# A four-stage image block with a mixture of experts: the value bias as a product, its eviction on ScalarE, wide nibble columns, new orders of the steps

### What does this kernel compute?

```python
# x: (8, 128, 32, 32); every stage adds to x, after a norm over the channels
x = x + window_attention(_ln_c(x), wq, wk, wv, wo)      # 8x8 windows, softmax(q k^T / sqrt(128)) v, then wo
x = x + nibble_adder(_ln_t(x), Wa, ba, Ws, bs)        # argmax of 16 columns > 0.5, three small layers, one-hot answer
x = x + channel_attention(_ln_c(x), w_offset, w_deform, b_deform)   # sigmoid gate of the mean per channel
x = x + experts(_ln_t(x), gate_w, w1, b1, w2, b2)     # 8 experts, top 2, capacity 1280, gelu
```

### What was edited?

Six edits. The seven loads for the folding go from SyncE's queue to ScalarE's, with a semaphore of their own, and TensorE waits for the folded constants and keys at their first use. The row `bvo_row` is split into three bf16 parts that add up to it (`bvo3`), and a bf16 product with ones puts it into PSUM ahead of the value products. ScalarE in place of VectorE evicts the value, by a plain copy. In the nibble stage, eight operations of 64 columns (one per tile, with a scale and a bias) become two over the whole image. The orders of TensorE, ScalarE and VectorE are new, and two steps of GpSimd's trade places. GpSimd clears the new tile of the split bias.

```diff
@@ -66,71 +66,70 @@
 
 ORDER = {
     "tensor": """
-        front.turn_x.0 front.turn_xn.0 attend.query.0 attend.v0.0 attend.scores.0 front.turn_x.1 attend.v1.0
-        attend.turn_p.0 attend.pv.0 front.turn_xn.1 attend.query.1 attend.v0.1 attend.scores.1 adder.turn_f.0
...
+        front.turn_x.0 front.turn_xn.0 attend.query.0 attend.v0.0 attend.scores.0 attend.v1.0 front.turn_x.1
+        attend.turn_p.0 attend.pv.0 front.turn_xn.1 attend.query.1 attend.v0.1 attend.scores.1 attend.v1.1
...
     "scalar": """
-        window.copy.0 front.turn_x.0 front.scale.0 front.turn_xn.0 attend.query.0 window.copy.1 attend.exp.0
...
+        window.copy.0 front.turn_x.0 front.scale.0 front.turn_xn.0 attend.query.0 window.copy.1 attend.v0.0 attend.v1.0
+        attend.exp.0 front.turn_x.1 attend.turn_p.0 front.scale.1 front.turn_xn.1 attend.query.1 attend.v0.1
...
     "vector": """
-        front.norm.0 attend.v0.0 attend.v1.0 attend.shift.0 attend.probs.0+front.norm.1 attend.add.0 nibble.norm.0
-        nibble.decode.0 attend.v0.1 attend.v1.1 attend.shift.1 adder.answer.0 gate.norm.0 attend.probs.1+front.norm.2
-        attend.add.1 nibble.norm.1 gate.offsets.0 nibble.decode.1 gate.value.0 gate.sigmoid.0 attend.v0.2
-        gate.add.0+attend.v1.2 attend.shift.2+dispatch.norm.0 attend.probs.2+adder.answer.1 gate.norm.1
...
+        front.norm.0 attend.shift.0 attend.probs.0+front.norm.1 attend.add.0 nibble.norm.0 nibble.decode.0
+        attend.shift.1 attend.probs.1+adder.answer.0 gate.norm.0 front.norm.2 attend.add.1 nibble.norm.1 gate.offsets.0
+        nibble.decode.1 gate.value.0 gate.sigmoid.0 gate.add.0 attend.shift.2 dispatch.norm.0 attend.probs.2
+        adder.answer.1 gate.norm.1 front.norm.3+attend.add.2 nibble.norm.2 dispatch.top2.0
...
     "gpsimd": """
...
-        scatter.second.1 dispatch.power.3 gate.power.4 front.power.6 nibble.power.5 scatter.first.2 scatter.second.2
+        scatter.second.1 dispatch.power.3 front.power.6 gate.power.4 nibble.power.5 scatter.first.2 scatter.second.2
...
         block = ctx.enter_context(nc.Block())
 
 
-        small_loads = [
+        fold_loads = [
             (wq[:], A["wq"]), (wk[:], A["wk"]), (wv[:], A["wv"]), (woT[:], A["woT"]),
             (bq[:], A["bq"]), (bv[:], A["bv"]),
             (bo_row[:], A["bo"].partition_broadcast(P)),
+        ]
+
+
+        small_loads = [
             (woff[:].rearrange("p k j -> p (k j)"), A["woff"].partition_broadcast(P)),
             (wdef[:], A["wdef"].partition_broadcast(P)),
             (bdef[:], A["bdef"].partition_broadcast(P)),
...
             pool.memset(vals[:], 1.0)
             pool.memset(feat[:], 0.0)
             pool.memset(ones_b[:], 1.0)
+            pool.memset(bvo3[:], 0.0)
             pool.memset(mean_w[:], 1.0 / PIX)
             pool.memset(cum[:], 0.0)
             pool.iota(ramp16[:].rearrange("p j n i -> p (j n) i"), pattern=[[0, 3 * TI], [-1, 16]], base=16,
@@ -621,6 +628,9 @@
 
         @block.scalar
         def _(act):
+
+            for dst, src in fold_loads:
+                act.dma_start(dst, src).then_inc(s["fold_in"], 16)
 
             def half(buf, h):
                 return buf[:, h * HALF:(h + 1) * HALF]
@@ -668,6 +678,12 @@
                     for h in range(2):
                         act.wait_ge(s["q_done"], 2 * b + h + 1)
                         act.activation(half(q_sb, h), fb[h][:], ACT.Identity, bias=bqk[:]).then_inc(s["q_saved"], 1)
+                elif step in ("v0", "v1"):
+                    h = int(step == "v1")
+                    used(act, "av_done", 2 * b)
+                    act.wait_ge(s["v_done"], 2 * b + h + 1)
+                    act.activation(v_sb[:, h * HT:(h + 1) * HT, :], fb[0][:].rearrange("p (t c) -> p t c", c=P), ACT.Copy
+                                   ).then_inc(s["v_saved"], 1)
                 elif step == "exp":
                     used(act, "p_turned", b)
                     used(act, "sums_done", b)
@@ -768,7 +784,7 @@
         @block.tensor
         def _(pe):
             def fold():
-                pe.wait_ge(s["small_in"], 16 * len(small_loads))
+                pe.wait_ge(s["fold_in"], 16 * len(fold_loads))
 
                 pe.matmul(gx[:, 0:P], wv[:], woT[:], start=True, stop=True)
 
@@ -783,8 +799,6 @@
                 for t in range(2):
                     last = pe.matmul(misc[:, t:t + 1], keyrow[:, t, :], ident[:, 0:1], start=True, stop=True)
                 last.then_inc(s["key_ps"], 1)
-                pe.wait_ge(s["folded"], 1)
-                pe.wait_ge(s["keys"], 1)
 
             pe.wait_ge(s["ident_ready"], 1)
 
@@ -811,6 +825,8 @@
             def attend(step, b):
                 xnT = xnTs[b % 2]
                 if step == "query":
+                    if b == 0:
+                        pe.wait_ge(s["folded"], 1)
                     for h in range(2):
                         used(pe, "t1_added", 2 * (b - 1) + h + 1)
                         pe.wait_ge(s["xnT_saved"], 2 * b + h + 1)
@@ -818,14 +834,19 @@
                         pe.matmul(fb[h][:], wqk[:], xnT[:, cols], start=True, stop=True).then_inc(s["q_done"], 1)
                 elif step in ("v0", "v1"):
                     h = int(step == "v1")
+                    if step == "v0" and b == 0:
+                        pe.wait_ge(s["bias_split"], 1)
+                        pe.wait_ge(s["keys"], 1)
                     if h == 0:
                         pe.wait_ge(s["q_saved"], 2 * b + 1)
                     else:
                         pe.wait_ge(s["v_saved"], 2 * b + 1)
+                    pe.matmul(fb[0][:], ones_b[0:PARTS * GROUP, :], bvo3[:].unsqueeze(1).to_broadcast([PARTS * GROUP, HT, P]),
+                              start=True, stop=False)
                     for t in range(HT):
                         j = h * HT + t
                         last = pe.matmul(fb[0][:, t * P:(t + 1) * P], xnT[:, j * P:(j + 1) * P], wov[:],
-                                         start=True, stop=True)
+                                         start=False, stop=(t == HT - 1))
                     last.then_inc(s["v_done"], 1)
                 elif step == "scores":
 
@@ -1029,11 +1050,21 @@
 
             def constants():
                 dve.wait_ge(s["fold_ps"], 1)
-                dve.wait_ge(s["small_in"], 16 * len(small_loads))
+                dve.wait_ge(s["fold_in"], 16 * len(fold_loads))
                 dve.tensor_copy(wov[:], gx[:, 0:P])
                 dve.tensor_copy(wqk[:], gx[:, 2 * P:3 * P])
                 dve.tensor_copy(bqk[:], gx[:, 3 * P:3 * P + 1])
-                dve.tensor_tensor(bvo_row[:], gx[:, P:2 * P], bo_row[:], ALU.add).then_inc(s["folded"], 1)
+                dve.wait_ge(s["pool_consts"], 1)
+                link(dve.tensor_tensor(bvo_row[:], gx[:, P:2 * P], bo_row[:], ALU.add))
+                dve.sem_inc(s["folded"], 1)
+                for q in range(PARTS):
+                    row = slice(q * GROUP, q * GROUP + 1)
+                    link(dve.tensor_copy(bvo_one[:], bvo_row[:]))
+                    if q < PARTS - 1:
+                        link(dve.tensor_tensor(bvo_left[:], bvo_row[:], bvo_one[:], ALU.subtract))
+                        link(dve.tensor_copy(bvo_row[:], bvo_left[:]))
+                    link(dve.tensor_copy(bvo3[row, :], bvo_one[row, :]))
+                dve.sem_inc(s["bias_split"], 1)
                 dve.wait_ge(s["key_ps"], 1)
                 link(dve.tensor_copy(keycol[:], misc[:, 0:2]))
 
@@ -1043,7 +1074,7 @@
                 last.then_inc(s["keys"], 1)
                 dve.wait_ge(s["keys"], 1)
 
-                dve.wait_ge(s["pool_consts"], 1)
+                dve.wait_ge(s["small_in"], 16 * len(small_loads))
                 for k in range(3):
                     link(dve.tensor_scalar(woff_sh[:, k, :], shift[:, 0, :], woff[:, k, 0:1], None, ALU.mult))
                     for j in (1, 2):
@@ -1098,14 +1129,7 @@
                         constants()
 
             def attend(step, b):
-                if step in ("v0", "v1"):
-                    h = int(step == "v1")
-                    used(dve, "av_done", 2 * b)
-                    dve.wait_ge(s["v_done"], 2 * b + h + 1)
-                    dve.tensor_tensor(v_sb[:, h * HT:(h + 1) * HT, :], fb[0][:].rearrange("p (t c) -> p t c", c=P),
-                                      bc(bvo_row[:].unsqueeze(1), [P, HT, P]), ALU.add).then_inc(s["v_saved"], 1)
-                    yield
-                elif step == "shift":
+                if step == "shift":
 
                     scores = fb[1][:].rearrange("p (j k) -> p j k", k=WT)
                     dve.wait_ge(s["scores_done"], b + 1)
@@ -1139,11 +1163,10 @@
                         split_weights()
                     m2 = m2s[b % 2]
                     wait_alone(dve, "shift_n", b + 1)
-                    for j in range(TI):
-                        last = dve.tensor_scalar(yn[:, j, :], T[:, b * TI + j, 0:64], brs[:, j:j + 1], bsh[:, j:j + 1],
```

(83 more changed lines are left out.)

### Where does the old version spend its time?

The page is one execution under the profiler, slowest core; times in us unless marked ns, Lnnn a source line. Parts: engine busy times, 40 slices in busy tenths (PEclk is TensorE's granted clock), DMA queues, the critical chain, the costliest instruction groups (busy, mean ns, idle before and its releaser), DMA issues.

```text
span 570.7 us, 9206 instructions
## 1 busy us (share of the span) xinstructions
PE 407.4 (71%) x2804; PEld 316.1 (55%) x2804; DVE 361.7 (63%) x1528; ACT 270.2 (47%) x594; POOL 282.8 (50%) x316
## 2 busy tenths in 40 slices
PE   3676777878768788787576412019999999999524
PEld 2553755756557477565445312016788877886423
DVE  2572889998896978989974713003243334349987
ACT  3534687787747668586555131005333433333102
POOL 6020212215767637867775777631555445555700
PEclk9976597696966867879675655559999999999958
DMA  4037690010189201101010000021313331259988
GB/s 136 3 118 301 225 416 35 27 39 6 54 323 401 72 1 40 40 21 49 19 35 8 11 9 9 1 95 53 111 53 117 119 121 61 96 197 415 352 314 342
DMA packets 28299, 69.10 MB, mean 121 GB/s; under 512 B 7097, under 2 KB 12299, under 8 KB 28256
## 3 DMA queue, kind: packets, MB, share of 16 engines
q1 hardware_dynamic: 21600, 57.90, 27.7%
q0 software_dynamic: 6656, 10.69, 5.6%
HBM read 31.51 MB, written 40.27 MB: 126 GB/s over the span
## 4 chain that ended last, share of the span: by engine, by line
PE 38%; DVE 20%; POOL 12%; issue 12%; ACT 7%; SPq 6%; DMA 3%; POOLq 0%; DVEq 0%; ACTq 0%
POOL slots L537 10%; PE gx L974 6%; PE fb L960 5%; PE md L960 5%; DVE T L1345 5%; SPq L448 5%; PE misc L974 4%; PE md L883 2%; PE fb L855 2%; PE md L889 2%; PE gx L917 2%; PE fa L947 1%; DMA slots<-xr,slot 1%; PE gx L794 1%; DVE yn L1143 1%
## 5 line engine op out<-in xcount | busy, mean ns | idle before, releaser
L537 POOL DMA_INDIRECT slots<-xr,slot x128 | 131.8, 1030 | 41.0 <-issue 41.0
L610 POOL DMA_INDIRECT pair<-yo,dest x60 | 58.3, 971 | 69.5 <-DVE yo L1335 60.3
L753 ACT ACTIVATE he<-fb,b1c 128x512 f32<-128x512 f32 (+1 forms) x48 | 29.2, 616 | 116.2 <-PE fb L960 116.2
L1333 DVE TENSOR_TENSOR yo<-gx,b2r 128x256 f32<-128x256 f32 x24 | 10.2, 424 | 64.9 <-PE gx L974 64.8
L974 PEld LDWEIGHTS gx<-w,he 128*128 128x128 f32 x384 | 46.6, 192 | 7.7 <-issue 6.7
L974 PE MATMUL gx<-w,he 128*128 128x128 f32 x384 | 46.8, 275 | 0.0
L960 PE MATMUL fb<-gT,w 128*128 128x512 f32 (+1 forms) x96 | 39.7, 537 | 0.4 <-DVE gT L1309 0.4
L794 PE MATMUL gx<-ident,xr 128*128 128x128 f32 x64 | 15.8, 393 | 32.8 <-ACT xr L640 26.9
L528 POOL TENSOR_TENSOR rrs<-rvar,mhalf 128x8 f32<-128x8 f32 x8 | 13.2, 1644 | 52.0 <-DVE rvar L1083 52.0
L960 PE MATMUL md<-gT,w 128*128 128x512 f32 (+1 forms) x96 | 38.3, 521 | 0.0
L640 ACT ACTIVATE xr<-T,dsh,drs 128x128 f32<-128x128 f32 x64 | 25.5, 480 | 26.0 <-POOL dsh L530 17.9
(11 more groups left out here) (230 smaller groups left out, 1038.1 us busy)
## 6 DMA issues: line engine op xcount, KB each, us to landing
pair<-zero SPq DMA_DIRECT2D x16, 512.0 KB, 7.0
late<-zero SPq DMA_DIRECT2D x16, 512.0 KB, 7.2
slots<-empty SPq DMA_DIRECT2D x8, 660.0 KB, 7.9
g<-slots SPq DMA_DIRECT2D x8, 660.0 KB, 5.2
xin<-in_x SPq DMA_DIRECT2D x8, 512.0 KB, 4.1
w<-in_w SPq DMA_DIRECT2D x16, 256.0 KB, 2.9
slots<-xr,slot POOLq DMA_INDIRECT x128, 2.3
q_sb<-pair SPq DMA_DIRECT2D x2, 512.0 KB, 7.0
```

Source lines behind the costliest of these rows:

```text
L537: pool.indirect_dma_start(out=slots_d.ap(), out_offset=bass.IndirectOffsetOnAxis(ap=slot[b % 2][:, k, j:j + 1], axis=0), in_=xr[b % 2][:, ...
L610: pool.indirect_dma_start(out=table.ap(), out_offset=bass.IndirectOffsetOnAxis(ap=dest[par][:, t:t + 1], axis=0), in_=yo[par][:, t, :], in ...
L753: act.activation(he[q % 2][:, f, 0:n], first_ps[f][:, 0:n], ACT.Gelu, bias=b1c[:, bass.ds((2 * i + par) * FC + f, 1)]).then_inc(s["gelu_do ...
```

### How long did it take before?

| | before |
|---|---|
| median of 3 runs | 577.41 us (571.68 to 579.94) |
| the profiled execution: own time | 573.33 us |
| its span in the trace | 570.7 us |
| mean granted TensorE clock | 0.794 |
| TensorE matmul busy over the span | 407.4 us (71%) |
| VectorE busy | 361.7 us (63%) |
| ScalarE busy | 270.2 us (47%) |
| GpSimd busy | 282.8 us (50%) |

### What was predicted before the run?

It took SyncE's load queue, then VectorE up to the first scatter, then GpSimd until 376 us as the bound. First scatter 12 us sooner plus 4 us of GpSimd's waits gave 16 us: 577.4 to 561 us, range 549 to 575.

### Did it help?

Run time went down by 1.3%.

The changed kernel takes 569.87 us (median of 16 runs, 565.2 to 577.43) against 577.32 us before: 7.4 us less, a ratio of 0.9872 with a 95% interval of 0.9844 to 0.9901. Faster was right, but 16 us were forecast. The profiled execution took 570.66 us, with a span of 568.8 us. That of before took 573.33 us, 4 us under its own median, so the spans of the two traces lie only 1.9 us apart. Sizes are therefore taken from the timed ratios, and for where the time goes the changed kernel's trace is set beside that of a kernel nearer to its own median where there is one.

A forecast was written before the change was run, and what follows sets the result against it.

The forecast's parts named there:

- 3.3 us: Queue of SyncE at the head: seven loads, about 0.48 us each, leave the queue gating the adder weights' split, saving 3.3 us.
- three images' evictions and columns: VectorE ahead of the first scatter: 2.6 us an image from evictions and wide columns, 7.8 us over three images.
- shorter waits: Ahead of the first scatter: about 1 us less waiting for the value product.
- VectorE loses two evictions, 1.38 us an image, on the path: VectorE's image work before the first scatter: two evictions of 0.69 us leave it, saving 1.38 us an image.
- a way to no gain: TensorE and ScalarE, made busier, replace VectorE and GpSimd's waits grow by the ramp's saving: end near 580 us; no separate chance.
- The saving of 1.22 us an image: Nibble stage on VectorE: eight operations of 0.325 us become two of about 0.69 us, saving 1.22 us an image.
- the first scatter comes 12 us sooner, with three images' savings ahead of it: Up to GpSimd's first scatter: loads 3.3 us, three images 7.8 us and waits about 1 us bring it 12 us sooner.
- then GpSimd sets the pace: From the first scatter until 376 us the chain runs mostly through GpSimd, which scatters 128 tiles and stands only where VectorE is late.
- a sixth of them goes: GpSimd's 24 us of waits for variances after the first scatter: shorter VectorE work may take a sixth, 4 us.
- 164 us of scatters: GpSimd's scatter work behind the first scatter: 164 us, expected to stay unchanged.
- The sum: All savings together: 16 us less, 577.4 becoming about 561 us.

### Why the prediction had the direction right and the size wrong

**The main cause.** The gain comes from the nibble columns, eight VectorE operations an image made into two. Made alone in the old kernel, this edit gave 570.86 us (a ratio of 0.988 to before), the full change 569.87 us (0.9872). Undone alone in the changed kernel, it gave 578.08 us (1.0012, 0.9964 to 1.0061). The other edits together, the value's move, the loads and the new orders, are thus worth nothing that shows, within about 3 us either way. The forecast added 3.3 us for the loads, 7.8 us for three images' evictions and columns, 1 us for shorter waits and 4 us for GpSimd's waits, 16 us in all; 7.4 us were measured. So faster came true by the columns alone, of which the forecast had counted 3.7 us.

**The loads: the step "3.3 us" failed.** The forecast took seven issues of 0.48 us off SyncE's queue. Behind the small loads, the queue's next entry was a load of the second image that waits for ScalarE's window copy, and ScalarE, busy with those seven issues and its table load, ended that copy at 6.7 us. The queue stood from 3.97 to 6.72 us; 0.7 us of the 3.3 were left at the last block load, and image 0's first variance came 1.1 us later. With the loads moved alone the kernel took 577.3 us, a ratio of 0.9999 (0.9968 to 1.003).

**The value: the step "VectorE loses two evictions, 1.38 us an image, on the path" failed as a gain.** VectorE did lose them, and its time is worth something: two idle operations of the same length an image, 10.5 us in all, added to the changed kernel cost 5.4 us (3.0 to 7.9). But the move was paid for elsewhere. With only the value moved, and the evictions put into ScalarE's old list, the kernel took 583.9 us (ratio 1.012), and with the new orders and the moved loads it stood at 1.0012, not at a gain. TensorE's bias products, 0.39 us each in the median, are not the price: without them the kernel with only the value moved still had a ratio of 1.011, and the changed one 0.9901 beside 0.9872. What remains is the hand-over, an eviction of 0.59 us in the ordered list of ScalarE, the splitting of the bias, and how the orders fit these. The prediction had named a way to no gain, that TensorE and ScalarE take VectorE's place. The chain of the changed kernel looks like it: up to the first scatter it has about 19 us of VectorE, 47 of TensorE and 28 of ScalarE, where it had 47, 31 and 11. But that is not the value's doing alone, for with the value moved, the new orders and the narrow columns back VectorE still has 24% of the chain, more than the 20% before. The engines' paths seem to be nearly equally long: the idle operations alone raised VectorE's share of the chain from 15% to 26%. Where the price of the move lies, in ScalarE's added work, in its place in the list or in the orders, no run splits; that stays open.

**The wide columns: two errors, one each way.** The saving of 1.22 us an image was mis-sized. It was eight times the mean of one, 325 ns, less two of 0.69 us. But the eight narrow operations, which need nothing from one another, overlap: back to back they took 1.88 us in all, so that two wide ones save 0.5 us of VectorE's time. Where the step alternates with another it saves more: at image 4 the decoding started 1.94 us after the first column operation instead of 3.38 us, of which about 0.6 us is work moved behind it. Over the whole span VectorE was busy 3.7 us less than with the narrow columns back, 0.46 us an image. The Trainium skill, Perfetto Trace Analysis, Optimizing Scalar/DVE Operations, says that the latency in the profile exceeds the busy time because the end of one instruction overlaps with the next; these rows agree.

**The path: the steps "the first scatter comes 12 us sooner, with three images' savings ahead of it" and "then GpSimd sets the pace" failed.** The first scatter came at 142.6 us, against 140.1 before. It does not set the end: with every edit but the new orders it came at 137.6 us, and that kernel took 580.55 us. And behind it, from 140 to 282 us, the chain before had about 42 us of TensorE, 26 of ScalarE and 18 of VectorE, beside some 50 us of GpSimd and its issues. Between the first scatters of images 0 and 4 the changed kernel needs 138.6 us, 34.7 us an image; only from image 4 on do the intervals, 29.8 us to image 5's, no longer depend on the columns. With the columns narrow again the first scatter came 2.1 us later but image 4's 7.4 us later, and from then on the lag stayed. All eight nibble steps lie ahead of that point, the last at 278.2 us, where the forecast counted three and a share. Eight savings of 0.5 to 0.85 us are 4 to 7 us, near the measured 6.3 and 8.1 us, but the traces do not show them as eight equal steps. Of the changed kernel's lead of 7.3 us at the last image, 3.5 us come between the first scatters of images 1 and 2, where TensorE's 233 products took 30.1 us at a mean granted clock of 0.74 instead of 33.7 us at 0.67. That the columns bring the gain is shown; how much of it is VectorE's shorter work, and how much TensorE's clock that went with it, is not.

**GpSimd's waits: the step "a sixth of them goes" failed.** They were to shrink by 4 us; they were 24.3 us and are 24.7. The forecast's 164 us of scatters is not what its row gives, 123.6 us busy and 38.3 us between for 120 of 128; this did not enter the sum.

**The sum** had the right sign and twice the size. Loads, value and waits gave nothing; the columns alone gave 6.3 us (old kernel) or 8.1 us (changed kernel), where 3.7 us were counted for them. That this term came out within a factor of about two is luck: the saving of one image was put too high, and the number of images too low.

### What carries over to other kernels?

Before work is moved off the busiest engine, look at what stands second in the same stretch: here, from 70 to 140 us, VectorE was busy 91% and TensorE 80% of it, and moving work brought nothing, while making work cheaper on its own engine brought 6 to 8 us. Idle work added to one engine, and work taken from the other, tell how near the two are: here the first cost 5.4 us and the second gave nothing. When issues are taken out of a queue, read the next entry that waits, and who releases it, for that bounds the saving. And before an engine with long back-to-back work is taken to set the pace, compare its intervals from image to image with that work: here they were 34.7 us up to image 4 and 20.5 us, its scatters alone, only at the last image.

### What had not been expected of the hardware

- Eight column operations of 64 elements, each 0.3 us long in the profile, take 1.88 us back to back, 0.235 us for each, while two chained ones of 512 elements take 1.4 us. Mean duration times count overstates these small operations by about 40% (2.6 against 1.88 us). The Trainium skill, VectorE: DVE Perf Modes, on the extra latency of SBUF sources, gives 691 ns for an f32 addition of 512 elements; the rows have 686 and 688.
- A list's order was worth more than any edit: the same parts took 580.55 us with the old orders and 569.87 us with the new, and 591.28 us with the value put back on VectorE under orders that were not made for it.
- Sixteen bf16 products of 512 columns, 6.9 us of TensorE's time in the changed kernel, showed in no timed run when they were taken out (ratios 1.011 beside 1.012, and 0.9901 beside 0.9872).
